# The four-head attention stage of a graph network kernel: joining two products inside TensorE's transposition, and three sets of factors moved into PSUM

## The edit

The own loop's product is no longer added to the sum by DVE. `turn` issues, in place of each transposition, two matrix products with the identity as the moving operand, one of z[0] and one of z[1], which accumulate in the same PSUM block. ScalarE waits for the products of the chunk before until it rewrites z[1]. The factors of the payload, of the scaled sum and of the finished rows are read from PSUM: the second stays one operation with another target, the first and the third each get a small copy on DVE ahead of them (128x32 and 128x8).

```diff
-            share = sb("share", [P, 2, J, H])
+            alpha = sb("alpha", [P, J, H])
...
-            z_turned = ps("z_turned", [P, 2 * J, P])
+            z_turned, factors = ps("z_turned", [P, 2 * J, P]), ps("factors", [P, J, 2 * H + 1])
+            beta, pay_factor, inverse_root = factors[:, :, 0:H], factors[:, :, H:2 * H], factors[:, :, 2 * H]
...
-                                sp.wait_ge(end_dve.sem, end_dve.after(n - RING, "z"))
+                                sp.wait_ge(loop_made.sem, loop_made.after(n - RING))
+                                sp.nop(nofuse=True)
+                                sp.wait_ge(loops.sem, loops.after(n - RING, "qadd"))
...
-                    if end and kind == "heads":
-                        joined(end, J)
...
+                    inverse_roots.done(v.tensor_copy(inverse_root[:, 0:count], small[:, 3, 0:count]))
+                    v.wait_ge(inverse_roots.sem, inverse_roots.after(n))
                     row_done.done(v.tensor_tensor(row[:, h, 0:count, :], y[:, b, 0:count, :],
-                                                  small[:, 3, 0:count].unsqueeze(2).to_broadcast([P, count, D + 2]), ALU.mult))
+                                                  inverse_root[:, 0:count].unsqueeze(2).to_broadcast([P, count, D + 2]), ALU.mult))
...
+                        acc.done(v.tensor_copy(pay_factor, ex[:, b, 1, :, :]), "factor")
+                        v.wait_ge(acc.sem, acc.after(n, "factor"))
                         for q in range(H):
                             last = v.tensor_tensor(pay[:, :, q * D:(q + 1) * D], ot[:, :, 8:],
-                                                   ex[:, b, 1, :, q].unsqueeze(2).to_broadcast([P, J, D]), ALU.mult)
+                                                   pay_factor[:, :, q].unsqueeze(2).to_broadcast([P, J, D]), ALU.mult)
...
-                    end_dve.done(v.tensor_tensor(share[:, 0, :, :], fin[:, 0, :, :], most[:, 3, :, :], ALU.mult), "beta")
+                    end_dve.done(v.tensor_tensor(beta[:, :, :], fin[:, 0, :, :], most[:, 3, :, :], ALU.mult), "beta")
...
                         last = v.tensor_tensor(z[:, 0, 0:count, part], state[:, h, 0:count, part],
-                                               share[:, 0, 0:count, q].unsqueeze(2).to_broadcast([P, count, D]), ALU.mult)
+                                               beta[:, 0:count, q].unsqueeze(2).to_broadcast([P, count, D]), ALU.mult)
...
-                def joined(c, count):
-                    n = c.n
-                    v.wait_ge(end_dve.sem, end_dve.after(n, "z0"))
-                    v.wait_ge(loop_made.sem, loop_made.after(n))
-                    for q in range(H):
-                        part = slice(q * D, (q + 1) * D)
-                        last = v.tensor_tensor(z[:, 0, 0:count, part], z[:, 0, 0:count, part], z[:, 1, 0:count, part], ALU.add)
-                    end_dve.done(last, "z")
...
                     a.wait_ge(end_dve.sem, end_dve.after(n, "alpha"))
+                    if begun(c, 1):
+                        a.wait_ge(end_pe.sem, end_pe.after(n - 1, "z3"))
...
-                    t.wait_ge(end_dve.sem, end_dve.after(n, "z"))
+                    t.wait_ge(end_dve.sem, end_dve.after(n, "z0"))
+                    t.wait_ge(loop_made.sem, loop_made.after(n))
...
-                            last = t.transpose(z_turned[:, 4 * i + r, :], z[:, 0, j, q * P:(q + 1) * P], g.ident[:, :])
+                            t.matmul(z_turned[:, 4 * i + r, :], lhsT=z[:, 0, j, q * P:(q + 1) * P], rhs=g.ident[:, :], start=True, stop=False)
+                            last = t.matmul(z_turned[:, 4 * i + r, :], lhsT=z[:, 1, j, q * P:(q + 1) * P], rhs=g.ident[:, :], start=False, stop=True)
```

More of the change, by code:

```diff
@@ L1128, in attend_edges @@
             small, row = sb("small", [P, 4, J]), sb("row", [P, RING, J, D + 2])
-            z_turned = ps("z_turned", [P, 2 * J, P])
+            z_turned, factors = ps("z_turned", [P, 2 * J, P]), ps("factors", [P, J, 2 * H + 1])
+            beta, pay_factor, inverse_root = factors[:, :, 0:H], factors[:, :, H:2 * H], factors[:, :, 2 * H]
+            inverse_roots = Step(sem(f"{name}_inverse_roots"))
             back = ps("back", [P, 2, 512])
@@ L1139, in attend_edges @@
             "heads": "sadd score keep top fall fallen rise"}[kind]), Engine(sem(f"{name}_act"), "ex")
-        acc = Engine(sem(f"{name}_acc"), ("factor " if kind == "edge" else "") + "pay weight tops " + (RUN_STEPS if kind == "edge" else " ".join(f"run{j}_{q}" for j in range(J) for q in range(H))))
+        acc = Engine(sem(f"{name}_acc"), "factor pay weight tops " + (RUN_STEPS if kind == "edge" else " ".join(f"run{j}_{q}" for j in range(J) for q in range(H))))
         if kind == "heads":
             loops = Engine(sem(f"{name}_loops"), "qadd loop")
-            end_dve = Engine(sem(f"{name}_end_dve"), "most f1 f2 g1 g2 g3 beta al0 alpha z0 z")
+            end_dve = Engine(sem(f"{name}_end_dve"), "most f1 f2 g1 g2 g3 beta al0 alpha z0")
             end_act = Engine(sem(f"{name}_end_act"), "z0 z1 z2 z3")
@@ L1566, in shares @@
                     need("g3")
-                    end_dve.done(v.tensor_tensor(share[:, 0, :, :], fin[:, 0, :, :], most[:, 3, :, :], ALU.mult), "beta")
+                    end_dve.done(v.tensor_tensor(beta[:, :, :], fin[:, 0, :, :], most[:, 3, :, :], ALU.mult), "beta")
                     end_dve.done(v.tensor_tensor(most[:, 4, :, :], fin[:, 1, :, :], most[:, 3, :, :], ALU.mult), "al0")
                     need("al0")
-                    end_dve.done(v.tensor_scalar(share[:, 1, :, :], most[:, 4, :, :], -1.0, None, ALU.add), "alpha")
+                    end_dve.done(v.tensor_scalar(alpha[:, :, :], most[:, 4, :, :], -1.0, None, ALU.add), "alpha")
                 def scaled(c, count):
@@ L1642, in _ @@
                     c = FIX
-                    v.wait_ge(end_dve.sem, end_dve.after(NCH - 1, "z"))
+                    v.wait_ge(end_dve.sem, end_dve.after(NCH - 1, "z0"))
+                    v.wait_ge(loop_made.sem, loop_made.after(NCH - 1))
                     v.tensor_copy(mine[:, c.slot, 0, :], g.fix_x2[:, :]).then_inc(set_up, 1)
@@ L1652, in _ @@
                     scaled(c, 1)
-                    joined(c, 1)
                     y_rows(c, 1, g.fix_b2[:, :].unsqueeze(1))
@@ L1707, in loop_products @@
                     a.wait_ge(end_dve.sem, end_dve.after(n, "alpha"))
+                    if begun(c, 1):
+                        a.wait_ge(end_pe.sem, end_pe.after(n - 1, "z3"))
                     for j in range(count):
                         for q in range(H):
-                            last = a.activation(z[:, 1, j, q * D:(q + 1) * D], mine[:, h, j, 8:], ACT.Copy, scale=share[:, 1, j, q:q + 1])
+                            last = a.activation(z[:, 1, j, q * D:(q + 1) * D], mine[:, h, j, 8:], ACT.Copy, scale=alpha[:, j, q:q + 1])
                     loop_made.done(last)
```

## The computation

```python
x = (meta_x @ W).reshape(N, HEADS, DIM)              # HEADS 4, DIM 64
logits = leaky_relu(a_src[src] + a_dst[dst], 0.2)    # edges and one own loop per node
seg_max = segment_max(logits, dst)
ex = exp(logits - seg_max[dst])
alpha = ex / (segment_sum(ex, dst) + 1e-16)
out = segment_sum(x[src] * alpha[:, :, None], dst)   # the edges' sum and the own loop's share
return out.mean(axis=1) + bias
# then: x = layernorm(x + out)
```

## The kernel as it stood

| What | us |
|---|---|
| time, median of 3 runs (7845.86 to 7853.25) | 7846.81 |
| time of the profiled execution | 7848.96 |
| its span | 7847.2 |
| DVE busy in the whole span | 5636.5 (72%) |
| GpSimd busy in the whole span | 5060.2 (64%) |
| four-head stage: first scaled sum of the first chunk starts at | 4660.2 |
| same for the last of the 49 chunks | 5647.79 |
| last rows of the last chunk made at | 5672.12 |
| GpSimd's wait for a store, in the gathers left over, ended at 5677.09 | 24.05 |
| start of GpSimd's last left-over gather | 5757.0 |
| DVE copy of 128x8 factors into PSUM, in the stage after (mean) | 0.262 |

### Profiler output for the unedited kernel

The page is one execution under the profiler, slowest core; times in us unless marked ns, Lnnn a source line. Parts: engine busy times, 40 slices in busy tenths (PEclk is TensorE's granted clock), DMA queues, the critical chain, the costliest instruction groups (busy, mean ns, idle before and its releaser), DMA issues. The chain is left out here.

```text
span 7847.2 us, 77955 instructions
## 1 busy us (share of the span) xinstructions
PE 3003.6 (38%) x14049; PEld 2397.4 (31%) x14049; DVE 5636.5 (72%) x16922; ACT 2918.2 (37%) x6588; POOL 5060.2 (64%) x5145
## 2 busy tenths in 40 slices
PE   4776711211111116777656634545400000164232
PEld 1222200111111116666645634445400000154221
DVE  6667688787777757787779969999834444375774
ACT  3555524343333334444434436666500000022111
POOL 0002774777777767777666547777567777777577
PEclk9888855555555558888856655555555555576555
DMA  8884208111111115555579944444321111575332
GB/s 103 110 116 98 73 16 69 28 27 27 27 27 26 26 40 157 176 174 175 169 249 311 310 146 147 152 144 152 130 71 45 46 45 46 98 229 162 92 102 63
DMA packets 786586, 864.08 MB, mean 110 GB/s; under 512 B 469876, under 2 KB 483428, under 8 KB 779805
## 3 DMA queue, kind: packets, MB, share of 16 engines
q1 hardware_dynamic: 572556, 684.47, 30.8%
q0 software_dynamic: 163408, 175.42, 10.8%
q10 hardware_dynamic: 50240, 0.60, 0.6%
HBM read 419.15 MB, written 480.23 MB: 115 GB/s over the span
## 5 line engine op out<-in xcount | busy, mean ns | idle before, releaser
L164 POOL DMA_INDIRECT T<-slot_at,home_row x393 | 434.4, 1105 | 817.4 <-DVE home_row L728 677.4
L1235 POOL DMA_INDIRECT e_ahead<-XA,index x392 | 425.9, 1086 | 181.5 <-issue 119.2
L1247 POOL DMA_INDIRECT e_other<-X,index x392 | 422.9, 1079 | 174.5 <-issue 117.3
L3050 POOL DMA_INDIRECT e_got<-G,index x392 | 370.4, 945 | 240.8 <-issue 112.0
L1903 POOL DMA_INDIRECT e_mine<-T,index x392 | 376.4, 960 | 201.0 <-issue 118.6
L2401 PE MATMUL e_turned<-ident,e_own_x 128*128 128x128 f32 x196 | 54.6, 434 | 1168.6 <-DVE e_own_x L1985 1168.6
L3684 POOL DMA_INDIRECT out_rows<-e4s_out,index x392 | 381.3, 973 | 165.7 <-issue 117.9
L1915 POOL DMA_INDIRECT X<-e_row,index x392 | 384.4, 981 | 127.4 <-issue 118.8
L1258 POOL DMA_INDIRECT XA<-e4d_sent,index x392 | 384.2, 980 | 119.4 <-issue 119.1
L1247 POOL DMA_INDIRECT e4d_other<-X,index x392 | 372.4, 950 | 136.1 <-issue 118.2
L2551 POOL DMA_INDIRECT e_mine<-X,index x392 | 374.0, 954 | 130.6 <-issue 119.2
(11 more groups left out here) (705 smaller groups left out, 13187.4 us busy)
## 6 DMA issues: line engine op xcount, KB each, us to landing
XA<-e_n_xa SPq DMA_DIRECT2D x49, 1056.0 KB
SUMS<-e_state SPq DMA_DIRECT2D x49, 1056.0 KB, 5.2
e4n_n_xa<-XA SPq DMA_DIRECT2D x49, 1056.0 KB
X<-e_n_row SPq DMA_DIRECT2D x49, 576.0 KB
X<-pl_x SPq DMA_DIRECT2D x98, 268.0 KB, 2.9
e_n_x<-X SPq DMA_DIRECT2D x49, 536.0 KB
B<-e_n_b SPq DMA_DIRECT2D x49, 528.0 KB
e_n_b<-B SPq DMA_DIRECT2D x49, 528.0 KB
```

The lines of the kernel that those rows point to most:

```text
L164: gp.indirect_dma_start(out=words, out_offset=bass.IndirectOffsetOnAxis(ap=home_row[:, t:t + 1], axis=0), in_=slot_at[:, t:t + 1], in_offs ...
L1235: gp.indirect_dma_start(out=ahead[:, b, j, :], out_offset=None, in_=g.XA[0:SLOTS, :], in_offset=bass.IndirectOffsetOnAxis(ap=index_of(g, 0 ...
L1247: gp.indirect_dma_start(out=other[:, h, j, :], out_offset=None, in_=others[:, :], in_offset=bass.IndirectOffsetOnAxis(ap=index_of(g, s, 1, ...
```

## Forecast, written ahead of the run

DVE was taken to bound the four-head stage at 20.74 us a round; 2.48 us off and 0.5 on, taken as 18.8 us, gave 90 us over 48 rounds, less some 10 at the end: 7768 us, range 7735 to 7820.

## On the chip

New time over old: 0.9872, so faster.

The changed kernel takes 7749.23 us (median of 4 runs, 7746.24 to 7751.25) against 7849.41 us for the kernel before on the same chips (7845.86 to 7853.25): a ratio of 0.9872, 95% interval 0.9855 to 0.9889, or 100 us less. Run once more beside later experiments it gave 0.9872 again (0.9857 to 0.9887).

The account below looks back on a forecast made before the run.

Parts of the forecast that it names:

- DVE's round: DVE in the four-head stage: falls from 20.74 to about 18.7 us, 96 us less over 48 rounds.
- the two small copies with their waits: Added on DVE: estimated at 0.5 us a round together, from a copy of 0.262 us.
- The addition itself: Removed from DVE in the four-head stage: 2.48 us less a round.
- the little that I added because two bounds lay close: Round taken as 18.8 us, not DVE's 18.7, since TensorE's loop of waits was put at 18 us.
- TensorE's ring: Products (about 9.5 us), last-quarter copy (0.5) and 32 ScalarE activations (7.8) close in 18 us, just under DVE's time.
- The clock: TensorE starts each round's products briefly at half clock, then reaches full clock: about 9.5 us for the products.
- The way to a slower kernel: TensorE stays at 1.2 GHz, 23 us a round, stage 110 us longer, 7960 us; slower by over 0.2%: 0.10.
- The end of the stage: Last chunks of the four-head stage run through a longer chain: some 10 us of the gain lost.
- GpSimd: In the four-head stage it needs under 18.5 us a round, so it should not hold the gain back.

Follow-up runs that it names:

- a second relief of 1.24 us: Against the whole change, DVE multiplies the payload for two heads only and uses those for all four: 7729.95 us, ratio 0.9835 to the kernel before, round 17.88 us.

## Review

### Why the prediction was right, point by point

**The main cause.** In the four-head stage DVE was busy 98% of the time and a round took 20.61 us on average. The change took an addition of 2.48 us a round away from it and put two small copies in; the round became 18.44 us. 48 rounds of 2.17 us are 104 us, against 100 us measured (7849.41 to 7749.23 us): a few us went back at the end of the stage. With the joining by TensorE alone, and all factors left where they were, the kernel took 0.9870 of the time before; with the factors moved alone, 1.0015. So the joining is the gain. The addition's going relieved two engines: DVE, which set the round, and GpSimd, which was close behind it (below).

**DVE's round: right in kind, 0.3 us too dear.** The prediction set the two small copies with their waits at 0.5 us a round, from a copy of 0.262 us in another stage. They are 0.16 and 0.19 us, and the factors moved alone lengthened the round by 0.24 us (20.61 to 20.85). The forecast gain was 90 us by the rounds less 10 us at the end, 80 in all; measured were 104 by the rounds and 100 in all. Of the 14 us by which the rounds were forecast too low, the copies are 12 (0.26 us in 48 rounds). The addition itself was taken slightly too dear (the next operation starts 2.40 us after it, not 2.48), which is 4 us the other way, and the remaining 6 are rounding and the little that I added because two bounds lay close.

**TensorE's ring: right.** The prediction saw that 32 f32 products are 64 records where 16 transpositions were 16, and that products, last copy and ScalarE's 32 activations form a ring (each waits for the one before, and the next round's products for the last) with room for about 9.5 us of products. They took 9.4 us on average. With transpositions of the sum alone in their place, the own loop left out, the round was 18.45 us, no shorter. With 32 records more it was 21.33 us and the kernel slower than before (1.0045). So TensorE's work was free in the middle of the stage by a thin margin, on average about 0.3 us a round and in some rounds nothing, and not because TensorE had half its time free. That DVE's round and the ring lay this close was foreseen; that the ring stayed below it was a near thing.

**The clock: right.** The way to a slower kernel was that TensorE stays at 1.2 GHz. By 2 us windows of the profile after, it starts each round's products at 1.2 GHz and is granted 2.4 within them; the columns are busy time of PE, PEld, DVE, ACT and POOL, then the granted clock, the DMA share and GB/s:

```profile
5210.00:5212.00 2.00, 1.92 (x9) 1.92 (x10) 2.00 (x11) 0.03 (x1) 1.70 (x2) 0.50 0.47 65
5212.00:5214.00 2.00, 2.00 (x11) 2.00 (x11) 1.93 (x9) 0.62 (x1) 1.39 (x3) 0.50 0.95 361
5214.00:5216.00 2.00, 2.00 (x18) 2.00 (x17) 1.86 (x10) 1.03 (x3) 1.54 (x2) 0.87 1.03 403
5216.00:5218.00 2.00, 2.00 (x21) 2.00 (x20) 1.70 (x7) 1.97 (x3) 1.55 (x2) 1.00 0.88 307
...
5224.00:5226.00 2.00, 0.00 (x0) 0.00 (x0) 2.00 (x12) 2.00 (x10) 1.61 (x2) 0.69 0.25 52
```

After some 4.2 us of products the clock rises and the records in 2 us go from 11 to 21; in the pause before the next round's products it falls again. At 1.2 GHz throughout, the 64 records at the 0.213 us spacing of the first ones would have been 13.6 us (the prediction had 14.5), by this estimate over 4 us more than they took, against some 0.3 us of room. No run held the clock down; the nearest is the kernel with 32 records more, whose products took 3.6 us longer and which was slower than the kernel before. The Trainium skill, page "TensorE: Matmul & The Clock Gate", section "What's actually happening", has the same two levels and says that the higher one comes only after sustained work. The trace agrees.

**The end of the stage: right in kind, too large.** The prediction took 10 us off for the last chunks, which run through a longer chain. The last three distances between row products (18.33, 11.31 and 10.57 us before, 17.52, 7.98 and 13.50 after) shrank by 1.2 us together, where three rounds of the middle shrank by 6.5: 5 us went back there. At the start of the stage the first row product came 4.6 us sooner after the first scaled sum than before. In all, the stage gave 100.8 of the 104 us. The store that ends the stage landed 10.2 us earlier with transpositions of the sum alone (905.9 against 916.1 us, counted from the stage's first scaled sum). So 10 us is what the long products cost there in the changed kernel; but against the kernel before, the addition has gone from the same chain.

**GpSimd: the outcome right, the reason missing.** The prediction said that GpSimd needs under 18.5 us a round and would not hold the kernel back, and gave no working. The kernel before does not bear that out: its 142 issues in 200 us took 1.11 us each, with 0.30 us before each, and 14 of those are 19.7 us a round. That was just below DVE's 20.6 us, and above the 18.7 us that the prediction gave DVE. Had the issues stayed so long, GpSimd would have set the round at about 19.7 us, and the gain would have been some 45 us, about half of the 80 us forecast (an estimate from these rows). It came out because the change shortened the issues too, which the prediction does not mention; in that it was lucky. With all factors in SBUF and DVE relieved of the addition, GpSimd's issues took 1.01 us, 18.3 us a round, and cost what the missing copies gave; the kernel was no faster than with the whole change (0.9870 against 0.9872), where they took 0.95 us, 17.5 us a round. So the larger part of GpSimd's relief came from the addition's going. GpSimd's rows beside DVE's operations show where the time sits. In the kernel before, the first beside the addition of two SBUF operands, the second beside the payload's product:

```profile
5250.03 2.43 POOL L1235 DMA_INDIRECT e_ahead<-XA,index  x1 [0.30 <-issue]
...
5256.51 1.10 POOL L1247 DMA_INDIRECT e_other<-X,index  x1 [0.30 <-issue]
```

With only the factors moved to PSUM, the issue beside the addition is still long (3.21 us), and none beside the products between 4700 and 5500 us took over 0.96 us:

```profile
5253.69 0.94 POOL L1249 DMA_INDIRECT e_other<-X,index  x1 [0.30 <-issue]
5254.94 3.21 POOL L1237 DMA_INDIRECT e_ahead<-XA,index  x1 [0.30 <-issue]
```

With the joining alone, the first beside the payload and the second beside the scaled sum, both with their factors in SBUF:

```profile
5254.81 1.10 POOL L1239 DMA_INDIRECT e_ahead<-XA,index  x1 [0.30 <-issue]
...
5258.71 1.31 POOL L1239 DMA_INDIRECT e_ahead<-XA,index  x1 [0.30 <-issue]
```

The Trainium skill, page "SBUF — State Buffer", section "Who interferes with whom", says that a DVE instruction with two SBUF inputs contends with a GpSimd instruction that reads SBUF, and that one with at most one SBUF input does not, outside DVE's two-port modes. The traces agree for these operations.

**What the change left behind.** The scaled sum's factor in PSUM costs no copy and spares GpSimd: the kernel with the joining and this factor alone took 0.9857 of the time before, the one with the joining and no factor moved 0.9870, on the same chip. The two copies cost DVE more than they spare. Without them the kernel took 7731.04 us against 7744.76 us of the whole change on the same chip. With ScalarE announcing its products by quarters too, 7722.91 us.

### What to carry to other kernels

Where one engine is busy for nearly all of a stage, work moved off it is worth its length times the rounds, here 2.17 us net in each of 48, as long as the engine that takes it stays inside its ring; add up that ring (here products, copy, activations, 18 us) and not the busy share of the engine. Check every engine near the bound in the same way before trusting the gain: issues times length plus gaps put GpSimd at 19.7 us of a 20.6 us round here, and only its shortened issues let the round fall to 18.4. When the bound engine is relieved, look for what stands next: here the ring at 17.9 us and GpSimd at 17.5 us, which made a second relief of 1.24 us worth only 0.56. Here a factor that could be written to PSUM where it is made was free, and the two that had to be copied there did not earn their copies.

### What the runs showed of the hardware

- A full f32 product of 128x128 took two records, at 0.213 us spacing each at a granted clock of 0.5 and 0.111 us at 1.0; a transposition by the transposing instruction took one.
- TensorE's clock rose with the change from 0.54 to 0.79 in the stage, so that four times the records for the turning took only 2.6 times as long (9.3 us in place of 3.56 in the rounds shown). With the transpositions in their place and the rest of the changed kernel kept, the granted clock was 0.55, though TensorE was busy for 464 of 800 us.
- GpSimd issued an indirect transfer in 0.94 us with DVE out of its way. In the rows shown an issue beside a DVE addition of two full SBUF operands took 2.43 and 3.21 us, one beside a product with a repeated factor in SBUF 1.10 and 1.31; over 800 us, issues that met the addition had a median of 2.2 us in the kernel before, and none that met a product with its factor in PSUM took over 0.97 us. DVE's payload product and scaled sum took as long in each case (the scaled sum 685 ns with its factor in SBUF, 681 in PSUM). The row product went from 741 to 704 ns. The place of its own factor does not explain that, since it took 701 ns with this factor in SBUF and only the scaled sum's in PSUM; the cause stays open.
